# Half of a one-hot table of rows made on GpSimd, and a new order of VectorE's work around it

## The diff under test

GpSimd makes the second half of `in_row` with two operations: the difference of each choice's row and the ramp 0 to 127, then a comparison of it with 0. It starts when `to_row` is there, signalled by a new semaphore; TensorE waits for this half on another new semaphore. VectorE makes only the first half. VectorE's sum of unit 0, which stood between the experts of the slots and the eight steps for the sources, now stands behind `h_lo` of unit 2, directly ahead of the sum of unit 1.

```diff
--- before.py
+++ after.py
@@ -906,6 +906,7 @@
         s_rank = sem("s_rank")
         s_pos = sem("s_pos")
         s_in_tile, s_in_row, s_inverse = sem("s_in_tile"), sem("s_in_row"), sem("s_inverse")
+        s_to_row, s_off, s_in_row_late = sem("s_to_row"), sem("s_off"), sem("s_in_row_late")
         s_source = sem("s_source")
         s_raw1, s_raw2 = [keep["s_raw1"], sem("s_raw1_odd")], [keep["s_raw2"], sem("s_raw2_odd")]
         s_w1h, s_w1l, s_w2h, s_w2l = (keep[k] for k in ("s_w1h", "s_w1l", "s_w2h", "s_w2l"))
@@ -1002,6 +1003,12 @@
                                             y[:, u % 2, j, :], None).then_inc(s_sent[u % 2], 16)
 
             pool.tensor_copy(order_b, small[:, EARLY:EARLY + 2 * P]).then_inc(s_order, 1)
+            late = slice(K_TOP * TILES // 2, K_TOP * TILES)
+            pool.wait_ge(s_to_row, 1)
+            pool.tensor_tensor(in_row[:, late, :], to_row[:, late].unsqueeze(2).broadcast_to([P, K_TOP * TILES // 2, P]),
+                               RAMP.unsqueeze(1).broadcast_to([P, K_TOP * TILES // 2, P]), ALU.subtract).then_inc(s_off, 1)
+            pool.wait_ge(s_off, 1)
+            pool.tensor_scalar(in_row[:, late, :], in_row[:, late, :], 0.0, None, ALU.is_equal).then_inc(s_in_row_late, 1)
             pool.wait_ge(keep["s_rows_d"], 16 * PAIRS)
             pool.wait_ge(s_source, 1)
             gather(FIRST)
@@ -1203,7 +1210,7 @@
             for i in range(K_TOP * TILES):
                 if i % (K_TOP * TILES // 2) == 0:
                     pe.wait_ge(s_in_tile, i * 2 // (K_TOP * TILES) + 1)
-                    pe.wait_ge(s_in_row, i * 2 // (K_TOP * TILES) + 1)
+                    pe.wait_ge(s_in_row_late if i else s_in_row, 1)
                 mm = pe.matmul(RB[:, INVERSE:INVERSE + 2 * SLOT_TILES], in_row[:, i, :],
                                in_tile[:, i].rearrange("p v a -> p (v a)"),
                                start=(i == 0), stop=(i == K_TOP * TILES - 1))
@@ -1385,7 +1392,9 @@
             issue(dve.tensor_scalar(pos_tile[:], places_of, 7, None, ALU.logical_shift_right))
             step(dve.tensor_scalar(pos_row[:], places_of, P - 1, None, ALU.bitwise_and))
             issue(dve.tensor_copy(to_tile[:], pos_tile[:]))
-            step(dve.tensor_copy(to_row[:], pos_row[:]))
+            dve.tensor_copy(to_row[:], pos_row[:]).then_inc(s_to_row, 1)
+            dve.wait_ge(s_to_row, 1)
+            dve.wait_ge(s_ro, done[0])
             n = K_TOP * TILES
             h1l(1, 0)
             h1l(1, 1)
@@ -1399,8 +1408,9 @@
                 dve.tensor_tensor(in_tile[:, i, 1, :], in_tile[:, i, 1, :],
                                   RAMP[:, i.start + 1:i.stop + 1].unsqueeze(2).broadcast_to([P, n // 2, SLOT_TILES]), ALU.mult
                                   ).then_inc(s_in_tile, 1)
-                dve.tensor_tensor(in_row[:, i, :], to_row[:, i].unsqueeze(2).broadcast_to([P, n // 2, P]),
-                                  RAMP.unsqueeze(1).broadcast_to([P, n // 2, P]), ALU.is_equal).then_inc(s_in_row, 1)
+                if part == 0:
+                    dve.tensor_tensor(in_row[:, i, :], to_row[:, i].unsqueeze(2).broadcast_to([P, n // 2, P]),
+                                      RAMP.unsqueeze(1).broadcast_to([P, n // 2, P]), ALU.is_equal).then_inc(s_in_row, 1)
 
             step(dve.tensor_tensor(cmp[:, 0:FULL, :], full_end.unsqueeze(1).broadcast_to([P, FULL, E]),
                                    RAMP[:, 0:FULL].unsqueeze(2).broadcast_to([P, FULL, E]), ALU.is_le))
@@ -1419,9 +1429,6 @@
             step(dve.tensor_scalar(slot_f[:], slot_f[:], float(E - 1), None, ALU.min))
             dve.tensor_copy(slot_e[:], slot_f[:]).then_inc(s_pos, 1)
 
-            dve.wait_ge(keep["s_rows_d"], 16 * PAIRS)
-            give(0)
-
             dve.wait_ge(s_inverse, 1)
             held_row, held_tile = (RB[:, INVERSE + i * SLOT_TILES:INVERSE + (i + 1) * SLOT_TILES] for i in range(2))
             issue(dve.tensor_scalar(place_f[:], held_tile, 1.0, float(DUMP - P), ALU.is_ge, ALU.mult))
@@ -1434,6 +1441,8 @@
             dve.tensor_tensor(sources[:], source_f[:], wrap_f[:], ALU.add).then_inc(s_source, 1)
             h1l(2, 0)
             h1l(2, 1)
+            dve.wait_ge(keep["s_rows_d"], 16 * PAIRS)
+            give(0)
             give(1)
             h1l(3, 0)
             h1l(3, 1)
```

## The program it belongs to

```python
logits = jax.nn.relu(xf @ Wr1 + br1) @ Wr2 + br2
gates = jax.nn.softmax(logits, axis=-1)
tg, ti = jax.lax.top_k(gates, K)             # K = 2 of E = 8 experts
tg = jax.nn.softmax(tg / K, axis=-1)
out = jax.nn.silu(xf @ Ws1 + bs1) @ Ws2 + bs2
for e in range(E):
    h = jax.nn.silu(xf @ We1[e] + be1[e]) @ We2[e] + be2[e]
    w = jnp.sum(tg * (ti == e), axis=-1)
    out = out + w[:, None] * h
```

## Where the time went without the edit

| | |
|---|---|
| time, median of 3 runs | 463.68 us (462.56 to 464.21) |
| profiled execution: time, span | 462.3 us, 460.5 us |
| busy: TensorE, VectorE, ScalarE, GpSimd | 94%, 80%, 68%, 41% of the span |
| TensorE's granted clock, mean | 0.996 |
| the same, 148 to 152.3 us | 1.00 |
| the same, 155.6 to 158 and 158 to 160 us | 0.65 and 0.57 |
| the same, 160 to 190 us | 1.00 |
| VectorE's next idle time over 0.3 us after 161 us | 0.36 us before `w_lo` at 162.05 us, ended by ScalarE |
| GpSimd idle before its first gather at 154.08 us | 33.52 us, ended by `sources` |

### One profiled run, no edit

The page is one execution under the profiler, slowest core; times in us unless marked ns, Lnnn a source line. Parts: engine busy times, 40 slices in busy tenths (PEclk is TensorE's granted clock), DMA queues, the critical chain, the costliest instruction groups (busy, mean ns, idle before and its releaser), DMA issues.

```text
span 460.5 us, 9043 instructions
## 1 busy us (share of the span) xinstructions
PE 430.9 (94%) x3414; PEld 391.7 (85%) x3414; DVE 370.0 (80%) x524; ACT 313.0 (68%) x577; POOL 188.1 (41%) x123
## 2 busy tenths in 40 slices
PE   2889999989999799999999999999999999999995
PEld 1766656437899699999999999999999999999995
DVE  3843976594489799799989979998997999885997
ACT  6872404374944569678977968797786879686465
POOL 3010699790000315583654556365485622231000
PEclk9999999999999899999999999999999999999999
DMA  8354341021000777587767857776785876303805
GB/s 287 110 162 150 97 195 46 21 71 47 0 2 2 255 289 268 174 280 278 269 224 231 311 178 275 281 268 219 241 297 192 268 283 243 104 34 108 271 1 183
DMA packets 28225, 83.08 MB, mean 180 GB/s; under 512 B 3525, under 2 KB 18446, under 8 KB 21398
## 3 DMA queue, kind: packets, MB, share of 16 engines
q1 hardware_dynamic: 24006, 71.49, 45.3%
q0 software_dynamic: 3744, 10.23, 6.0%
q10 hardware_dynamic: 432, 0.79, 0.5%
HBM read 72.78 MB, written 9.31 MB: 178 GB/s over the span
## 4 chain that ended last, share of the span: by engine, by line
PE 62%; DVE 8%; issue 2%; ACT 1%; DVEq 0%
PE psum L1170 30%; PE psum L1155 24%; PE psum L1148 4%; PE psum L1150 2%; PE psum L1184 2%; DVE h_lo L1282 1%; DVE odd L1402 1%; DVE scratch L1265 0%; DVE w L1242 0%; ACT h_hi L1058 0%; DVE odd L1399 0%; DVE odd L1396 0%; DVE x_split L1257 0%; DVE w_lo L1247 0%; DVE hrow L1494 0%
## 5 line engine op out<-in xcount | busy, mean ns | idle before, releaser
L994 POOL DMA_INDIRECT xs<-rows_d,sources x39 | 67.1, 1722 | 81.7 <-PE psum L1184 41.5
L1001 POOL DMA_INDIRECT ys_d<-y,places x39 | 64.1, 1644 | 85.8 <-DVE y L1298 79.1
L1170 PE MATMUL psum<-w,h_hi 128*128 128x256 f32 x464 | 83.8, 284 | 3.3 <-DVE h_lo L1282 3.3
L1155 PE MATMUL psum<-x_split,w 128*128 128x256 f32 x576 | 71.4, 283 | 3.6 <-issue 2.3
L1282 DVE TENSOR_TENSOR h_lo<-scratch,h_hi 128x1024 fp32r<-128x1024 f32 (+1 forms) x64 | 68.3, 1072 | 8.0 <-ACT h_hi L1058 6.4
L1170 PEld LDWEIGHTS psum<-w,h_hi 128*128 128x128 f32 x464 | 71.5, 191 | 3.7 <-issue 3.7
L1155 PEld LDWEIGHTS psum<-x_split,w 128*128 128x128 f32 x576 | 69.2, 188 | 5.2 <-issue 3.0
L1170 PE MATMUL psum<-w,h_lo 128*128 128x256 f32 x232 | 65.3, 281 | 0.0
L1170 PE MATMUL psum<-w_hi,h_hi 128*128 128x256 f32 x208 | 59.8, 287 | 0.0
L1170 PE MATMUL psum<-w_hi,h_lo 128*128 128x256 f32 x208 | 58.8, 283 | 0.0
L1170 PE MATMUL psum<-w_lo,h_hi 128*128 128x256 f32 x208 | 58.8, 283 | 0.0
(11 more groups left out here) (216 smaller groups left out, 909.3 us busy)
## 6 DMA issues: line engine op xcount, KB each, us to landing
raw<-in_W_dram SPq DMA_DIRECT2D x28, 1024.0 KB, 5.1
odd<-in_W_dram SPq DMA_DIRECT2D x24, 1024.0 KB, 5.2
image<-in_x_dram SPq DMA_DIRECT2D x6, 768.0 KB, 7.4
rows_d<-hrow SPq DMA_DIRECT2D x4, 512.0 KB, 2.9
raw<-ys_d SPq DMA_DIRECT2D x8, 256.0 KB, 4.4
odd<-ys_d SPq DMA_DIRECT2D x8, 256.0 KB, 6.4
image<-in_x_dram SPq DMA_DIRECT2D x4, 384.0 KB, 6.6
b_rows<-in_b_dram SPq DMA_DIRECT2D x1, 1152.0 KB
```

The lines of the kernel that those rows point to most:

```text
L994: pool.indirect_dma_start(xs[:, u % 2, j, :], None, rows_d, bass.IndirectOffsetOnAxis(ap=sources[:, tile:tile + 1].bitcast(U32), axis=0)). ...
L1001: pool.indirect_dma_start(ys_d, bass.IndirectOffsetOnAxis(ap=places[:, tile:tile + 1].bitcast(U32), axis=0), y[:, u % 2, j, :], None).then ...
L1155: mm = pe.matmul(to, w[wpar][:, c, i], x_split[:, par, part, c, :], start=(n == 0 and c == 0), stop=(n == 2 and c == 1))
L1170: mm = pe.matmul(RB[:, 0:M] if last and j else G2[par][:, j * M:(j + 1) * M], h[:, par, ic, j * P:(j + 1) * P], w[wpar][:, ic, :], start=( ...
```

## A guess before measuring

VectorE was taken to bound the kernel where the change acts; removing its 2.2 us pass, with the gain capped at VectorE's 2.4 us, gave 2.3 us in all: 461.4 us, range 460.1 to 463.9.

## On the chip

Slower: a run takes 1.0% more time than it did.

| | before | after |
|---|---|---|
| time, median of 5 runs | 463.68 us (462.56 to 464.25) | 468.19 us (466.59 to 469.05) |
| ratio, 95% interval | | 1.010 (1.0073 to 1.0126) |
| profiled execution: time, span | 462.3, 460.5 us | 469.05, 467.3 us |

The kernel is 4.5 us slower. The profiled execution is 6.8 us longer in its span, but about 2.2 us of that lie ahead of the change: `to_row` is ready at 139.1 instead of 136.9 us. 1.7 us of these come from 102 to 108 us, where TensorE's clock happened to fall in this execution (0.65 from 102 to 106 us, 1.00 before). So distances within the stretch are compared, not positions.

What follows compares the result with a forecast made beforehand.

Steps and rivals of the forecast that it cites:

- Step 1: VectorE's chain, 137 to 155.6 us: without the second pass over the rows it loses 2.2 us; sources at 150.8, not 153.2.
- Step 2: GpSimd from about 137.1 us: difference 4.8 to 6.8 us, comparison 2.5 to 5, ending at 144.5 to 149, mostly in time.
- Step 3: Sum of unit 0 (0.68 us) behind h_lo: TensorE's second product of unit 2 starts 1.8 us sooner, idle 1.5 us.
- Step 4: Behind the stretch: later work is bound by TensorE and keeps the gain, 2.3 us, or 1.8 if the clock falls anyway.
- The strongest way to the other side: GpSimd's passes over broadcast input and bf16 output take over 15 us, sources come late: about 465.5 us; slower, chance 0.10.

## Afterwards

### Why the prediction was wrong

It said 461.4 us (460.1 to 463.9) and gave a slower kernel a chance of 0.10; the kernel took 468.19 us against 463.68.

**The main cause.** GpSimd's two passes stop VectorE, and VectorE's work beside them is the path that sets the end. In the changed kernel its two `h_lo` of unit 1 took 5.78 us instead of 2.36, its first table of tiles 4.25 instead of 0.80, and a multiplication after it 1.22 instead of 0.40: 7.69 us lost for 2.8 us saved. With the same passes merely added to the kernel before, their result unused, the kernel took 471.37 us against 463.66. With the passes left out of the changed kernel it took 462.44.

**Step 1: VectorE's chain was taken over at its old durations.** This step failed. The prediction took 2.2 us off the chain, left all other operations as long as they were (the sources at 150.8 us instead of 153.2), and asked only whether GpSimd would be ready in time, as if the engines ran independently. From the start of `to_row` to that of `sources` the changed kernel took 21.00 us instead of 16.11. The two engines do not share a rate: the `h_lo` that began 0.05 us ahead of GpSimd's difference took its usual 1.22 us, and the next, begun beside it, took 4.63 and ended 1.1 us behind it, which is about its own length. The trace of before had shown it. Its timelines, VectorE's first and then GpSimd's:

```profile
97.63 0.68 DVE L765 SCALAR_TENSOR_TENSOR shift<-mv,rstd 128x4 f32<-128x4 f32 x1
98.24 2.28 DVE L786 TENSOR_TENSOR w<-raw,w 128x2048 fp32r<-128x2048 f32 x1
100.44 3.45 DVE L789 TENSOR_TENSOR x_split<-xT,x_split 128x512 fp32r<-128x512 f32 x2
```

```profile
97.03 1.27 POOL L306 TENSOR_TENSOR image<-prod 128x512 f32<-128x512 f32 x1
98.37 4.36 POOL L310 TENSOR_TENSOR image<-image 128x1024 f32<-128x1024 f32 x1
```

GpSimd's addition came second to a VectorE operation of 2.28 us and took 4.36 us instead of the 2.38 it takes undisturbed; VectorE's next two operations, 0.68 us each elsewhere, then took 3.45 together, and one on 4 elements took 0.68 instead of 0.16. The prediction used the means of this addition at its two places, 2.38 and 3.39 us, as a range of speed, and did not ask what made one mean a microsecond longer: it hid this 4.36. The Trainium skill's page "SBUF — State Buffer", section "SBUF: two separate sides", says that a VectorE instruction with two SBUF inputs contends with a GpSimd instruction that reads SBUF, and that whichever starts first has the shared ports for the whole instruction while the other blocks. The trace agrees for `h_lo`, 4.63 us against 1.22. It agrees less neatly for the table of tiles, which ended at 149.22 us while GpSimd's row of the comparison runs to 150.29. That row also begins at 144.06, while the second `h_lo` runs to 145.05, so some of its 6.23 us may be GpSimd's own wait.

**Step 2: GpSimd's speed.** GpSimd's difference was put at 4.8 to 6.8 us and took 4.65; the comparison at 2.5 to 5 us and took 6.23. The two ended 11.0 us after they began, against 7.3 to 11.8 estimated, and TensorE did not wait for them. This step held for the sum, though the comparison took longer than its range, beside a VectorE that worked too.

**Step 3: the order.** The sum of unit 0 was expected to be harmless behind `h_lo` of unit 2. With the order alone changed the kernel took 462.54 us against 463.66, no measurable difference. The fall of TensorE's idle time to 1.5 us, and with it of the slow clock, came true with the passes left out and the zeros written by ScalarE: the wait was 1.48 us, and the clock stayed at 1.00 until 162 us. In the changed kernel the wait was 1.78 us, and the clock still fell, to 0.67 from 164 to 166 and 0.50 from 166 to 168 us.

**Step 4: the gain would be kept.** Work behind the stretch was expected to be bound by TensorE and so to keep the whole gain. Apart from the main cause, the runs put this step in doubt and leave its size open. The prediction looked at VectorE and ScalarE behind the change and not at the DMA engines. In the kernel before, the tokens had 9.0 us from the first gather (154.08 us) to TensorE's transposes (163.04), and TensorE's slow clock gave them 1.5 us of that: the product ahead of the transposes took 7.4 us there, and 5.9 at full clock. With only GpSimd's difference added to the kernel before, TensorE waited 0.93 us instead of 3.30 ahead of that product, its clock stayed at 1.00, and then it stood 1.78 us for the gathered tokens: when the wait and the slow clock ahead of the transposes shrink, the tokens come last. With the passes left out of the changed kernel and ScalarE writing zeros, `sources` came 2.4 us sooner counted from the start of the stretch, but the kernel took 462.05 us against 462.73 (ratio 0.9955 to 1.0005), and TensorE waited 1.94 us for the tokens and went on at half its clock. That kernel does not route the second choices, and its gathers took 12.0% of the DMA engines' time for the same 0.66 MB that took 8.0% in the kernel before, so part of its wait may be its own. No run shows how much of the 2.3 us a kernel with a full table and no contention would keep.

**The strongest way to the other side** was named as GpSimd's passes taking over 15 us and the sources coming late. The kernel became slower, but GpSimd's passes took 11.0 us and were done 6.9 us before the inverse began. That they hold up VectorE stood among neither the steps nor the rivals.

### What to carry to other kernels

Work given to GpSimd is not free for VectorE when both work on SBUF: count, for each GpSimd pass, what VectorE does beside it, and ask which of it would stand still for the pass. Here 2.2 us moved off VectorE cost it 7.7. Not every operation stands: in the kernel before, VectorE's BATCH_NORM_STATS on PSUM took 0.41 to 0.43 us each, those beside GpSimd's additions too, and six multiplications with one input in PSUM took 1.21 to 1.22 us each, though the last ones had GpSimd beside them. Look for it in the trace before a change: the same line and shape, with one duration alone and another beside GpSimd. And a wait that a change removes may have covered a transfer: ask what lands last once the engine comes sooner.

### What the runs showed of the hardware

- A GpSimd memset, put in the place of the two passes and reading nothing, also stopped VectorE: `rev`, 8 elements per partition, took 1.81 us instead of 0.17 beside a memset of 1.80 us. The Trainium skill's page "SBUF — State Buffer", section "Who interferes with whom", names `tensor_scalar` among the operations that can take the pair of ports shared with GpSimd, and this is one; the trace agrees, with 1.81 against 0.17 us.
- GpSimd's comparison of 2048 bf16 elements in place took 6.23 us, longer than its difference of 2048 float elements with two inputs, 4.65 us. How much of the 6.23 us is its own work was not measured, since VectorE worked beside it in every run that had it.
- TensorE's clock fell behind waits of 1.78, 1.94, 3.09, 3.30 and 3.45 us, to between 0.50 and 0.69 in the windows behind them, for 3 to 6 us each; behind waits of 0.93, 1.46 and 1.48 us it stayed at 1.00. But with the difference alone added, it also stayed at 1.00 behind a wait of 1.78 us. So the same small wait can cost its own length, or twice as much.
- The same gathers (240 packets, 0.66 MB) took 7.7 to 8.1% of the DMA engines' time over 25 us in the five kernels that route every choice, and 12.0 and 13.6% in the two whose half table was zero. By the program a place without a token gathers row 0, and these two have more such places; that this is the reason was not isolated.
